# q, k, v projections of a fused transformer block: normalised rows split to two halves first and turned by DMA transpose instead of on TensorE

## What was changed

The rows `xn` are split by GpSimd as they are, tokens on partitions, into one buffer `x16` (high parts, then low parts of a token, 512 float16 values), one slot earlier than before; then SyncE issues two DMA transposes per batch, from `x16` to `xT`, both in SBUF. The step x on TensorE and its copy on ScalarE are gone, and q waits for the transposes.

```diff
@@ -35,7 +35,7 @@
 MSCALE = 64.0
 
 
-USES = {"x": -34, "q": -29, "k": -25, "v": -3, "o": 21, "proj": 26, "row": 31}
+USES = {"q": -29, "k": -25, "v": -3, "o": 21, "proj": 26, "row": 31}
 
 FIRST_HALF = {"q": -30, "k": -26, "v": -5, "proj": 25}
 S_LAG, T_LAG = -14, -1
@@ -326,9 +326,8 @@
 
         ckraw = sb("ckraw", [128, 2, 2, NC])
         xn = sb("xn", [128, 2, 256])
-        xT = sb("xT", [128, 512])
-        xTh = sb("xTh", [128, 2, 2, 256], F16)
-        xTl = sb("xTl", [128, 2, 2, 256], F16)
+        x16 = sb("x16", [128, 2, 512], F16)
+        xT = sb("xT", [128, 2, 4, 256], F16)
         qf = sb("qf", [128, 512])
         kf = sb("kf", [128, 512])
         qs = sb("qs", [128, 2, 2, N], F16)
@@ -380,6 +379,7 @@
         toki_h = sb("toki_h", [128, HOLD, 2], I32)
 
         s_const = sem("const_loaded")
+        s_xturn = sem("x_turned")
         s_made = sem("const_made")
         s_pmade = sem("pool_const_made")
         s_cleared = sem("rows_cleared")
@@ -505,6 +505,15 @@
                 wait(sp, ck_split, b.n - 1)
                 sp.dma_start(ckraw[:, par], ctx_kT[bass.ds(b.n, 1)].rearrange("a p c k -> p (a c) k")).then_inc(s_ck[par], 16)
 
+            def turn_x(b):
+
+                sp.wait_ge(x_split, b.n + 1)
+                if not (isinstance(b.n, int) and b.n < 2):
+                    sp.wait_ge(filled, use(b.shift(-2), "v") + 1)
+                settle(sp, sp_waits_over)
+                for t in (0, 1):
+                    sp.dma_start(xT[:, b.par, :, t * 128:t * 128 + 128], x16[:, t], transpose=True).then_inc(s_xturn, 16)
+
             def load_ctx_values(b):
                 wait(sp, pv_done, 4 * (b.n - 1))
                 if isinstance(b.n, int) and b.n == 0:
@@ -606,6 +615,8 @@
                             save_max(n, j)
                     if (n := due(b, h, -48)) and not (isinstance(n.n, int) and n.n == 0):
                         load_x(n)
+                    if n := due(b, h, -33):
+                        turn_x(n)
                     if n := due(b, h, -25):
                         save_q(n)
                     if n := due(b, h, -21):
@@ -728,11 +739,10 @@
                 pool.tensor_tensor(low, src, high, ALU.subtract).then_inc(done, 1)
 
             def split_x(b):
-                pool.wait_ge(emptied, use(b, "x") + 1)
-                if not (isinstance(b.n, int) and b.n < 2):
-                    pool.wait_ge(filled, use(b.shift(-2), "v") + 1)
+                pool.wait_ge(xn_ready, b.n + 1)
+                wait(pool, s_xturn, 32 * b.n)
                 settle(pool, pool_waits_over)
-                split(xTh[:, b.par].rearrange("p k t -> p (k t)"), xTl[:, b.par].rearrange("p k t -> p (k t)"), xT[:], x_high, x_split, b.n + 1)
+                split(x16[:, :, 0:C], x16[:, :, C:2 * C], xn[:], x_high, x_split, b.n + 1)
 
             def split_q(b):
                 pool.wait_ge(emptied, use(b, "q") + 1)
@@ -790,7 +800,7 @@
                         pool.wait_ge(oh_ready, n.n + 1)
                         settle(pool, pool_waits_over)
                         pool.tensor_tensor(sel[:], oh[:, 0], oh[:, 1], ALU.add).then_inc(sel_ready, 1)
-                    if n := due(b, h, -33):
+                    if n := due(b, h, -34):
                         split_x(n)
                     if n := due(b, h, ROW_SPLIT):
                         split_row(n)
@@ -864,9 +874,6 @@
                                     act.wait_ge(max_saved[j % 2], 32 * n.n + 16)
                                 last = act.mul(negs[:, j % 2], ctx_ps[0:8, NEG_AT:NEG_AT + 128], 1.0 / MSCALE)
                         last.then_inc(ctx_exp, 1)
-                    if n := due(b, h, USES["x"] + 1):
-                        wait(act, x_split, n.n)
-                        take(n, "x", xT[:])
                     if n := due(b, h, USES["q"] + 1):
                         wait(act, q_split, n.n)
                         take(n, "q", qf[:])
@@ -1034,25 +1041,22 @@
 
                 if halves[0] == 0:
                     wait(pe, emptied, use(b, name))
-                if name == "x":
-                    pe.wait_ge(xn_ready, b.n + 1)
-                    last = turn(lambda t, c: xn[:, t, c * 128:c * 128 + 128])
-                elif name in ("q", "k"):
+                if name in ("q", "k"):
                     w = wq if name == "q" else wk
                     if name == "q" and halves[0] == 0:
-                        pe.wait_ge(x_split, b.n + 1)
+                        pe.wait_ge(s_xturn, 32 * (b.n + 1))
                     for c in halves:
                         last = three(misc[:, c * 256:c * 256 + 256],
                                      lambda kk: w[:, 0, kk, c * 128:c * 128 + 128],
                                      lambda kk: w[:, 1, kk, c * 128:c * 128 + 128],
-                                     lambda kk: xTh[:, b.par, kk, :], lambda kk: xTl[:, b.par, kk, :])
+                                     lambda kk: xT[:, b.par, kk, :], lambda kk: xT[:, b.par, 2 + kk, :])
                 elif name == "v":
                     if isinstance(b.n, int) and b.n == 0:
                         pe.wait_ge(s_made, 2)
                     for t in halves:
                         last = three(misc[:, t * 256:t * 256 + 256],
-                                     lambda kk: xTh[:, b.par, kk, t * 128:t * 128 + 128],
-                                     lambda kk: xTl[:, b.par, kk, t * 128:t * 128 + 128],
+                                     lambda kk: xT[:, b.par, kk, t * 128:t * 128 + 128],
+                                     lambda kk: xT[:, b.par, 2 + kk, t * 128:t * 128 + 128],
                                      lambda kk: wv[:, 0, kk, :], lambda kk: wv[:, 1, kk, :])
                 elif name == "o":
                     pe.wait_ge(maxed, bank_use(*slot_of(b, BACK_SLOT[3]))[0] + 1)
```

## The computation

```python
def attention(x, context, w_qkv, w_proj, b_proj):
    qkv = (x @ w_qkv.T).reshape(B, N, 3, H, D).transpose(2, 0, 3, 1, 4)
    q, k, v = (qkv[0], qkv[1], qkv[2])
    k = jnp.concatenate([extra_k, k], axis=2)      # extra_k, extra_v: halves of context
    v = jnp.concatenate([extra_v, v], axis=2)
    attn = softmax(jnp.einsum('bhnd,bhmd->bhnm', q * scale, k), axis=-1)
    out = jnp.einsum('bhnm,bhmd->bhnd', attn, v)
    return out.transpose(0, 2, 1, 3).reshape(B, N, C) @ w_proj.T + b_proj

x = x + tanh(g_xattn[0]) * attention(layernorm(x), ctx_2048, w_qkv, w_proj, b_proj)
x = x + tanh(g_ffn[0]) * experts(layernorm(x), router_gate, gate_w, up_w, down_w)
```

## The kernel as it stood

| | |
|---|---|
| median of 3 runs | 2030.85 us (2026.92 to 2035.79) |
| the profiled execution: time, span | 2026.17 us, 2024.4 us |
| busy share of the span: PE, DVE, ACT, POOL | 94%, 68%, 49%, 44% |
| busy from 100 to 860 us (760 us): PE, DVE, ACT, POOL | 729.31, 650.25, 571.75, 606.06 us |
| the same stretch: granted TensorE clock, busy share of the DMA engines | 1.00, 0.60 |
| chain of work that ended last: PE, DMA | 47%, 1% of the span |

### Its profile

The page is one execution under the profiler, slowest core; times in us unless marked ns, Lnnn a source line. Parts: engine busy times, 40 slices in busy tenths (PEclk is TensorE's granted clock), DMA queues, the critical chain, the costliest instruction groups (busy, mean ns, idle before and its releaser), DMA issues. The chain is left out here.

```text
span 2024.4 us, 56643 instructions
## 1 busy us (share of the span) xinstructions
PE 1911.6 (94%) x18953; PEld 1441.1 (71%) x18953; DVE 1367.4 (68%) x4460; ACT 993.9 (49%) x2684; POOL 892.7 (44%) x1053
## 2 busy tenths in 40 slices
PE   4999999999999999866999999999999999999997
PEld 1455555555555555435888988988998998999897
DVE  6688888888888888747985555555555555555554
ACT  1677777777777777631233333333333333333332
POOL 4468888888888888540013312212121221212122
PEclk9999999999999999968999999999999999999999
DMA  3556666666656665524218436352252252252252
GB/s 107 147 167 204 194 190 190 191 192 192 191 192 193 193 192 184 186 77 132 77 28 235 107 59 200 95 155 38 35 155 38 38 150 40 38 160 30 39 159 27
DMA packets 289856, 264.11 MB, mean 130 GB/s; under 512 B 147730, under 2 KB 270484, under 8 KB 289684
## 3 DMA queue, kind: packets, MB, share of 16 engines
q1 hardware_dynamic: 264100, 227.08, 36.6%
q0 software_dynamic: 25584, 34.75, 9.6%
HBM read 316.76 MB, written 100.31 MB: 206 GB/s over the span
## 5 line engine op out<-in xcount | busy, mean ns | idle before, releaser
L931 PE MATMUL pair<-eT,wb 128*128 128x256 f16 (+1 forms) x7200 | 798.9, 262 | 17.0 <-DMA eT<-slots 17.0
L931 PEld LDWEIGHTS pair<-eT,wb 128*128 128x128 f16 x7200 | 649.9, 98 | 84.5 <-issue 15.5
L920 ACT ACTIVATE sg<-pair 128x256 f32<-128x256 f32 x540 | 207.4, 384 | 741.6 <-PE pair L931 741.6
L1596 DVE TENSOR_TENSOR h<-sg,pair 128x256 f32<-128x256 f32 x540 | 227.5, 421 | 458.2 <-ACT sg L920 457.3
L823 POOL DMA_INDIRECT out<-held,toki x122 | 192.5, 1578 | 723.9 <-DVE held L1517 641.9
L1270 DVE TENSOR_REDUCE negall<-pair 128x2 f32<-128x666 f32 x512 | 425.8, 833 | 58.0 <-PE pair L931 49.3
L853 ACT ACTIVATE p<-self_ps 128x512 f32<-128x512 f32 x512 | 305.3, 596 | 209.5 <-PE self_ps L931 204.3
L931 PE MATMUL pair<-kst,qst 48*128 48x333 f16 x1024 | 236.7, 313 | 6.2 <-DMA kst<-k_turn 4.6
L1511 DVE TENSOR_TENSOR hl<-h,hh 128x256 f16<-128x256 f32 x540 | 225.7, 418 | 0.0
L931 PE MATMUL ctx_ps<-wb,hh 128*128 128x256 f16 x1088 | 222.3, 272 | 1.9 <-ACT hh L908 1.6
L931 PE MATMUL o_ps<-wb,hh 128*128 128x256 f16 x1072 | 219.2, 272 | 0.0
(11 more groups left out here) (263 smaller groups left out, 2698.8 us busy)
## 6 DMA issues: line engine op xcount, KB each, us to landing
wb<-wsplit SPq DMA_DIRECT2D x76, 3072.0 KB, 13.4
wsplit<-wout SPq DMA_DIRECT2D x32, 768.0 KB
kst<-k_turn SPq DMA_DIRECT2D x128, 126.0 KB, 2.5
qst<-q_turn SPq DMA_DIRECT2D x128, 96.0 KB, 2.1
k_turn<-ks SPq DMA_DIRECT2D x32, 336.0 KB, 2.4
xb<-x SPq DMA_DIRECT2D x32, 256.0 KB, 2.9
q_turn<-qs SPq DMA_DIRECT2D x32, 256.0 KB, 2.1
wst<-gate_w SPq DMA_DIRECT2D x32, 256.0 KB, 2.8
```

The lines of the kernel that those rows point to most:

```text
L920: act.activation(sg[:, c % 2], bank[c % 4 // 2][:, c % 2, 0:TS], ACT.Silu, scale=1.0 / WS).then_inc(silu_done, 1)
L931: return pe.matmul(out_, l, r, start=start, stop=stop, **kw)
L1596: dve.tensor_tensor(h32[:, c % 2], sg[:, c % 2], bank[c % 4 // 2][:, c % 2, TS:2 * TS], ALU.mult).then_inc(mult_done, 1)
```

## A guess before measuring

The prediction took TensorE as the attention's likely bound at first sight, with VectorE setting the pace after the turns. 10 us gained, some 7 lost, gave 2027 us, range 2005 to 2060.

## Timing with the edit

Slower: a run takes 5.0% more time than it did.

The changed kernel takes 2133.23 us (2127.54 to 2138.55, 3 runs) against 2030.85 us: 1.0502 times the kernel before, 95% interval 1.0445 to 1.0559. So 102 us were added, 3.2 us for each of the 32 batches. The profiled execution has a span of 2131.5 us.

A forecast was written before the change was run, and what follows sets the result against it.

The forecast's parts named there:

- what the moved split costs VectorE: Attention, slot 14: GpSimd splitting beside the second normalisation costs up to 0.3 us more of VectorE per batch.
- the load of the row maxima: SyncE's queue in the attention: load pushed from 518.22 to about 521.3, some 2 us to land, just when wanted.
- the 28 us of their busy and idle time: Attention, TensorE: four turns of 0.65 us with 0.24 us idle ahead per batch, if all came off over 32 batches.
- the 0.3 us forecast: Attention, after the turns: TensorE moves forward only 0.3 us per batch, about 10 us in all, before VectorE sets the pace.
- strongest way to slower: SyncE's queue in the attention: transposes hold it another 1 us per batch, 32 us, about 2060 us; slower chance 0.34.
- The turned rows for q: Attention, q's input through SyncE's transposes: called about as tight as the row maxima, with no size of its own.

## Looking back

### Why the prediction was wrong

The prediction was 2027 us, 2005 to 2060, about no change; measured were 2133.23 us. The main cause is that GpSimd's split came one slot forward and then held VectorE: that split alone, added to the otherwise unchanged old kernel, made it 47 us slower. Second comes SyncE's order: with one load of row maxima put ahead of the transposes, the changed kernel took 2096.65 us, 37 us less. Together that would be 84 of the 102 us, but the two were measured on different kernels and need not add up; how the rest is shared wasn't isolated. So two steps of the forecast failed: what the moved split costs VectorE was put at up to 0.3 us per batch and was some 1.2 us, and the load of the row maxima was called in time, while TensorE waited for it.

- That taking the turns off TensorE would bring far less than the 28 us of their busy and idle time, since VectorE works without a pause in that stretch: no run contradicts it, and there was a second reason that I did not name. Where the turns stood, TensorE now waits 0.43 us for ScalarE's copy of the attention's output, so that slot 14 got only 0.25 us shorter; that this is near the 0.3 us forecast is luck. Even without any transposes the changed kernel took 2089.13 us. That is no better than the 2075.32 us of the old kernel with the early split added, which still has its turns. What the removal alone would bring, with no collision, was not reached: a later split moved the collision to the first normalisation (2075.69 us).
- That GpSimd, splitting beside the second normalisation, would cost up to 0.3 us of VectorE per batch: the mechanism is right, the size is not, and this is the term that failed most. I took it from one normalisation that had taken 0.55 us beside a copy; two of those are 0.37 us more than 0.73, not 0.3. Beside a subtraction of 1.16 us the two took 1.55 us instead of 0.73. And I did not ask which other VectorE instruction the moved work would meet: with x split earlier, GpSimd's split of the expert rows came forward as well, onto the update of the router's counters, which went from 0.15 to 1.02 us (a mean of 0.29 to 1.02 us from 300 to 700 us). That is 0.8 and 0.7 us per batch by the means, less 0.3 us by which two other instructions of the stretch got shorter: some 1.2 us net, in the very stretch that I had named as limited by VectorE. TensorE, too, took 1.2 us longer there, from the scores of slot 15 to those of slot 2.
- That SyncE would load the second group of maxima about 3.1 us later (518.22 to 521.3), just in time: my own terms give only 520.5 (the split at 516.3, 1.25 us of transposes, and the 2.97 us of issues that lay between 515.25 and 518.22), and it came 3.6 us later, measured from the save of the same maxima (7.33 us against 3.69). Each transpose takes 1.25 us to issue though it has half the rows of the experts' one, so 2.55 us for two and not 1.25 us. The larger error was where the maxima are wanted: I took the turned scores at 523.35, which belong to slot 4; slot 3, which needs this group, has its turned scores at 522.15 in the same trace. The 1.2 us between were my slack; slot 3 grew by 0.9 us. The forecast's strongest way to slower, a queue held up by another microsecond, was thus real, but putting the load ahead brought back only about a third of the loss.
- The turned rows for q, feared as about as tight, were in time: in the steady part no matmul of q waits for the transposes. The fear was fair all the same: with the load of the maxima put ahead and GpSimd's splits cut into pieces, q waited for them 8 times, 7.9 us in all.
- Not foreseen at all: TensorE's clock. The kernel before was granted 1.00 in the attention; the changed one 0.94 from 60 to 860 us. Periods of 27.6 us at 1.00 alternate, for most of the attention, with periods of some 30.4 us at a mean of 0.89, in which it falls from 2.4 to 1.2 GHz for some microseconds after a stretch with several waits. At full clock a period is 2.2 us longer than before; over 32 batches that would be about 70 of the 102 us, and the other 30 or so came with the lower clock (an estimate from these periods). With the early split alone, added to the old kernel, the clock hardly counts: most of its periods run at 1.00 and take 26.9 us against 25.5, which over 32 batches is about 45 of its 47 us (an estimate likewise).

### What to carry to other kernels

Before moving work of GpSimd, list which VectorE instructions will run beside it at the new place, and at the places of all that follows it on GpSimd; an engine's wait may be what keeps two engines apart. An in-order issuing queue is a resource like an engine: a new wait or a slow issue in it is paid by the next transfer that somebody needs soon, so put the urgent load ahead. And find the slot of the consumer from the schedule's own numbers before calling a transfer in time.

### What the runs showed of the hardware

A VectorE instruction can be held until a GpSimd instruction ends, whatever its own size: the update of 8 elements took 1.02 us beside a subtraction of 1.15 us, 0.15 us without it. Normalisations from SBUF to SBUF and operations on two SBUF tensors were held; the reductions of scores from PSUM kept their 0.83 us in all traces. With the GpSimd work cut into pieces of 0.3 to 0.44 us, the same update took 0.22 us and the two normalisations 0.90 instead of 1.55 us. The Trainium skill (SBUF — State Buffer, section "Who interferes with whom") describes it as one pair of SBUF ports that the two engines share by an exclusive lock for a whole instruction, taken by VectorE in its modes with two ports or with two SBUF inputs. The traces agree in which instructions were held and in that they ended close to the end of GpSimd's (522.11 beside 522.08).

Two DMA transposes of 128 rows within SBUF took 2.55 us of SyncE's issue time, as much for each (1.25 us) as one of up to 256 rows from DRAM in the experts.

With the transposes left out and GpSimd's split of x put later, one wait of TensorE of 1.26 us, ended at 570.96, stood ahead of about 3 us at the lower level of its clock; here are one microsecond of the wait and the next ones (columns: stretch, its length, busy us and instructions of PE, PEld, DVE, ACT, POOL, granted clock, DMA share, GB/s).

```profile
570.00:571.00 1.00, 0.04 (x1) 0.05 (x1) 1.00 (x3) 0.83 (x3) 0.55 (x1) 1.00 0.72 229
571.00:572.00 1.00, 1.00 (x7) 0.45 (x7) 0.77 (x4) 0.00 (x0) 0.00 (x0) 0.73 0.58 163
572.00:573.00 1.00, 1.00 (x5) 0.71 (x4) 0.85 (x4) 0.86 (x2) 0.00 (x0) 0.50 0.82 237
573.00:574.00 1.00, 1.00 (x10) 0.52 (x13) 0.96 (x3) 0.73 (x3) 0.58 (x1) 0.50 0.43 90
```
